# Cutting VectorE tasks into finer ones, copying high parts on ScalarE, and issuing the small loads from ScalarE

## What was changed

Five things are changed. (1) The high parts of q, of the self queries and of the context keys are written by ScalarE, in tasks of their own (q_hi, qs_hi, k_hi), between two VectorE tasks; ScalarE also copies the turned context keys out of PSUM (Kx). (2) The shift's task is cut in three (read from PSUM, and two halves of the spread), the rope task in two (read of qkv, and the rest), the split in two. (3) For the first four tiles ScalarE writes the second half of the spread and the squares for rope. (4) The assumed lengths in the planner are altered, which alters the order on all engines. (5) The 19 small loads are issued by ScalarE at its start and no longer by SyncE.

```diff
+LEAD = 4
-            add(DVE, 1800, at + 1 + 2 * n, c("k_parts", n), c("kv_read"), c("kT", 0) if n else None)
-            add(PE, (1300, 700)[n], at + 2 + 2 * n, c("kT", n), c("k_parts", n), take=U)
-            add(DVE, (1220, 370)[n], at + 2.5 + 2 * n, c("Kx", n), c("kT", n), ...
+            add(ACTE, 1000, at + 0.9 + 2 * n, c("k_hi", n), c("kv_read"), c("kT", 0) if n else None)
+            add(DVE, 1450, at + 1 + 2 * n, c("k_parts", n), c("k_hi", n))
+            add(PE, (950, 820)[n], at + 2 + 2 * n, c("kT", n), c("k_parts", n), take=U)
+            add(ACTE, (1700, 560)[n], at + 2.5 + 2 * n, c("Kx", n), c("kT", n), ...
-        add(DVE, 2650, at + 2, t("split"), t("q"), t("rstd"), old("turn_q"), free=[t("q")])
+        add(DVE, 650, at + 2, t("q_read"), t("q"), t("rstd"), old("split"), free=[t("q")])
+        add(ACTE, 800, at + 2.1, t("q_hi"), t("q_read"), old("turn_q"))
+        add(DVE, 1450, at + 2.2, t("split"), t("q_hi"))
-        add(DVE, 1150, at + 7.5, t("spread"), t("shift"), free=[t("shift")])
+        add(DVE, 260, at + 7.5, t("shift_in"), t("shift"), old("spread", 1, 1), free=[t("shift")])
+        for n in range(2):
+            add(*((ACTE, 950) if n and X < LEAD else (DVE, 530)), at + 7.55 + 0.05 * n, t("spread", n), t("shift_in"))
-        add(DVE, 3350, at + 15.5, t("rope"), t("qkv"), t("roots"), old("keys"), old("yr"), ...
+        add(DVE, 900, at + 15.5, t("qkv_in"), t("qkv"), t("roots"), old("rope"), old("yr"), ...
+        if X < LEAD:
+            add(ACTE, 480, at + 15.55, t("sq"), t("qkv_in"), old("rope"))
+        add(DVE, 2150 if X < LEAD else 2700, at + 15.6, t("rope"), t("sq") if X < LEAD else t("qkv_in"), old("keys"))
-        add(DVE, 2050, pair - 3, t("prep"), t("keys"), old("turn_qs"))
+        add(ACTE, 800, pair - 3.1, t("qs_hi"), t("keys"), old("turn_qs"))
+        add(DVE, 1450, pair - 3, t("prep"), t("qs_hi"))
-                add(PE, 530, pair, s, t("turn_qs"), t("turn_k"), take=U)
-                add(ACTE, 1000, pair + 0.3, e, s, take=EX, free=[s])
+                add(PE, 450, pair, s, t("turn_qs"), t("turn_k"), take=U)
+                add(ACTE, 1020, pair + 0.3, e, s, take=EX, free=[s])
...
@@ SyncE @@
-            for dst, src in small:
-                sp.dma_start(dst, src).then_inc(s_w, 16)
@@ ScalarE @@
+            def three_times(tok, src):
+                high = src.rearrange("p (h s d) -> p h s d", s=1, d=HD).to_broadcast([P, H, 3, HD])
+                return copy(tok[:, :, 0:3 * HD].rearrange("p h (s d) -> p h s d", d=HD), high, SCALE)
...
+            for dst, src in small:
+                act.dma_start(dst, src).then_inc(s_w, 16)
...
+                if what == "q_hi":
+                    _, rd, _, after = turn("q", 0, *at)
+                    act.wait_ge(rd, after)
+                    if X > 0:
+                        act.wait_ge(s_qx[(X - 1) % 2], 16 * ((X - 1) // 2 + 1))
+                    three_times(q_tok, qf[:]).then_inc(ev("q_hi"), 1)
+                if what == "qs_hi":
+                    act.wait_ge(ev("q_hat"), Y + 1)
+                    if Y > 0:
+                        act.wait_ge(s_qs[(Y - 1) % N_QS], 16 * ((Y - 1) // N_QS + 1))
+                    three_times(qs_tok, row(b, k, q_hat)).then_inc(ev("qs_hi"), 1)
```

More of the change, by code:

```diff
@@ L68, in ctx_of @@
         at = X_BATCH * b - 6
-        add(PE, 2600, at, c("kv"), x("load_ctx", 8 * b) if b else None, x("keys", ST * b - 5), take=U)
+        add(PE, 2850, at, c("kv"), x("load_ctx", 8 * b) if b else None, x("keys", ST * b - 5), take=U)
         add(DVE, 1270, at + 0.5, c("kv_read"), c("kv"), x("o", ST * b - ST - 1), x("k_parts", ST * (b - 1), 1), free=[c("kv")])
-        add(PE, 1200, at + 0.6, c("vr"), c("kv"), take=U)
+        add(PE, 1050, at + 0.6, c("vr"), c("kv"), take=U)
         add(DVE, 880, at + 0.7, c("vr_read"), c("vr"), x("o", ST * b - ST - 1), free=[c("vr")])
@@ L87, in cross @@
         add(POOL, 1750, at + 0.2, t("rstd"), t("stats0"), old("split", 2))
-        add(PE, 900, at + 1, t("q"), old("turn_q", 2), take=M)
-        add(DVE, 2650, at + 2, t("split"), t("q"), t("rstd"), old("turn_q"), free=[t("q")])
+        add(PE, 970, at + 1, t("q"), old("turn_q", 2), take=M)
+        add(DVE, 650, at + 2, t("q_read"), t("q"), t("rstd"), old("split"), free=[t("q")])
+        add(ACTE, 800, at + 2.1, t("q_hi"), t("q_read"), old("turn_q"))
+        add(DVE, 1450, at + 2.2, t("split"), t("q_hi"))
@@ L90, in cross @@
         add(SP, 60, at + 2.5, t("turn_q"), t("split"), old("key", 2, 2), lag=3900)
         for c in range(6):
-            add(PE, 260 if c < 5 else 100, at + 4 + c / 3, t("row", c), t("turn_q"), ("Kx", 1, 0, b), take=M)
-            add(DVE, 600 if c < 5 else 800, at + 4.5 + c / 3, t("max", c), t("row", c), old("max", 1, 5), old("shift"), free=[t("row", c)])
-        add(PE, 120, at + 7, t("shift"), t("max", 5), take=M)
-        add(DVE, 1150, at + 7.5, t("spread"), t("shift"), free=[t("shift")])
+            add(PE, 230 if c < 5 else 130, at + 4 + c / 3, t("row", c), t("turn_q"), ("Kx", 1, 0, b), take=M)
@@ L96, in cross @@
+            add(DVE, 640 if c < 5 else 850, at + 4.5 + c / 3, t("max", c), t("row", c), old("max", 1, 5), old("shift"), free=[t("row", c)])
+        add(PE, 160, at + 7, t("shift"), t("max", 5), take=M)
+        add(DVE, 260, at + 7.5, t("shift_in"), t("shift"), old("spread", 1, 1), free=[t("shift")])
+        for n in range(2):
+            add(*((ACTE, 950) if n and X < LEAD else (DVE, 530)), at + 7.55 + 0.05 * n, t("spread", n), t("shift_in"))
         for n in range(3):
-            add(PE, 600 if n < 2 else 450, at + 8 + n / 4, t("key", n), t("spread"), take=U)
@@ L98, in cross @@
-            add(ACTE, 1000 if n < 2 else 600, at + 8.2 + n / 4, t("exp_key", n), t("key", n), take=EX, free=[t("key", n)])
-        add(PE, 2300, at + 9.5, t("o"), t("exp_key", 2), ("vr_read", 0, 0, b), take=M, free=[t("exp_key", n) for n in range(3)])
+            add(PE, 480 if n < 2 else 330, at + 8 + n / 4, t("key", n), t("spread", min(n, 1)), take=U)
+            add(ACTE, 1020 if n < 2 else 600, at + 8.2 + n / 4, t("exp_key", n), t("key", n), take=EX, free=[t("key", n)])
+        add(PE, 2000, at + 9.5, t("o"), t("exp_key", 2), ("vr_read", 0, 0, b), take=M, free=[t("exp_key", n) for n in range(3)])
@@ L100, in cross @@
         add(ACTE, 600, at + 9.8, t("o_copy"), t("o"), old("o_turn"), free=[t("o")])
-        add(PE, 640, at + 10.5, t("o_turn"), t("o_copy"), take=M)
+        add(PE, 950, at + 10.5, t("o_turn"), t("o_copy"), take=M)
         add(DVE, 700, at + 11, t("on"), t("o_turn"), old("on_turn"), free=[t("o_turn")])
-        add(PE, 400, at + 11.5, t("on_turn"), t("on"), take=M)
+        add(PE, 470, at + 11.5, t("on_turn"), t("on"), take=M)
         add(ACTE, 380, at + 11.8, t("on_copy"), t("on_turn"), old("xo"), free=[t("on_turn")])
-        add(PE, 1000, at + 12.5, t("xo"), t("on_copy"), take=M)
+        add(PE, 970, at + 12.5, t("xo"), t("on_copy"), take=M)
@@ L106, in cross @@
         add(DVE, 1050, at + 13, t("x1"), t("xo"), t("rstd"), old("y0"), free=[t("xo")])
-        add(PE, 400, at + 13.5, t("x1_turn"), t("x1"), take=M)
+        add(PE, 470, at + 13.5, t("x1_turn"), t("x1"), take=M)
         add(ACTE, 380, at + 13.8, t("x1_copy"), t("x1_turn"), old("qkv"), free=[t("x1_turn")])
-        add(POOL, 1400, at + 13.6, t("roots"), t("x1"), old("rope", 2), old("yr", 2))
+        add(POOL, 1850, at + 13.6, t("roots"), t("x1"), old("rope", 2), old("yr", 2))
         add(POOL, 2000, at + 14.5, t("y0"), t("roots"))
@@ L111, in cross @@
         add(PE, 1450, at + 14.5, t("qkv"), t("x1_copy"), ("centre", 0, 0, 0), take=M)
-        add(DVE, 3350, at + 15.5, t("rope"), t("qkv"), t("roots"), old("keys"), old("yr"), x("flush", ST * (b - 1) - 1), free=[t("qkv")])
+        add(DVE, 900, at + 15.5, t("qkv_in"), t("qkv"), t("roots"), old("rope"), old("yr"), x("flush", ST * (b - 1) - 1), free=[t("qkv")])
+        if X < LEAD:
+            add(ACTE, 480, at + 15.55, t("sq"), t("qkv_in"), old("rope"))
+        add(DVE, 2150 if X < LEAD else 2700, at + 15.6, t("rope"), t("sq") if X < LEAD else t("qkv_in"), old("keys"))
@@ L113, in cross @@
         add(POOL, 4050, at + 16, t("h_rs"), t("rope"))
         add(POOL, 600, at + 17, t("yr"), t("h_rs"), t("y0"))
-        add(DVE, 2050, at + 17.5, t("keys"), t("h_rs"), old("turn_k"), ("prep", 0, k, b - 2) if b >= 2 else None)
+        add(DVE, 2300, at + 17.5, t("keys"), t("h_rs"), old("turn_k"), ("prep", 0, k, b - 2) if b >= 2 else None)
         add(SP, 60, at + 18, t("turn_k"), t("keys"), ("scores", 2 * len(PAIRS) - 1, ST - 1, b - 2) if b >= 2 else None, lag=2700)
@@ L138, in own @@
                 halves.append(e)
-            add(PE, 1100, pair + 1, v, *(("mask",) + e[1:] if PAIRS[p][1] == n else e for e in halves), old("flush") if p == FIRST[n] else None, free=halves)
+            add(PE, 1000, pair + 1, v, *(("mask",) + e[1:] if PAIRS[p][1] == n else e for e in halves), old("flush") if p == FIRST[n] else None, free=halves)
```

(91 more changed lines are left out.)

4 lines of the change are left out of this document (2 added, 2 removed).

## The computation

```python
x = x + xattn(layernorm(x), ctx)     # x: 4 x 1024 x 256, ctx: 4 x 154 x 256, 16 heads of 16
x = x + ffn_block(layernorm(x))
# xattn:     q = h Wq' + bq; k, v from ctx; softmax(q k / 4) v; then Wo' and bo
# ffn_block: rmsnorm; q (16 heads), k, v (4 heads); rope and rmsnorm of q and k;
#            causal attention over 1024 tokens; out *= sigmoid(out @ Wg + bg); x += out @ Wo + bo
#            h2 = rmsnorm(x); expert = argmax(h2 @ Wr + br)                      # 8 experts
#            y = (u1 * sigmoid(u2)) @ W2[expert] + b2, u = h2 @ W1[expert] + b1  # hidden 512
#            return x + y
```

## Baseline

| | value |
|---|---|
| time, median of 3 (lowest to highest) | 1114.85 us (1107.38 to 1114.93) |
| profiled execution, its span | 1115.88 us, 1114.2 us |
| TensorE (PE) busy | 956.4 us (86%) |
| VectorE (DVE) busy | 761.6 us (68%) |
| ScalarE (ACT) busy | 522.9 us (47%) |
| GpSimd (POOL) busy | 552.3 us (50%) |
| waits of PE from 100 to 700 us, the three longest sums | for the spread shift 10.0 us, for x1 6.0 us, for the maxima 5.2 us |
| idle of ScalarE ahead of the exponentials, whole run | 221.2 us, 104.7 of them for the self scores of PE |

### One profiled run, no edit

How to read it: one execution, slowest core, us unless ns; L and a number is a source line. 1 busy time by engine, 2 the same in 40 slices (tenths; PEclk the granted TensorE clock), 3 DMA queues, 4 the chain that set the end, 5 groups by cost and what they waited for, 6 DMA issues and landing times. The chain is left out here.

```text
span 1114.2 us, 21272 instructions
## 1 busy us (share of the span) xinstructions
PE 956.4 (86%) x6757; PEld 533.7 (48%) x6759; DVE 761.6 (68%) x1946; ACT 522.9 (47%) x721; POOL 552.3 (50%) x760
## 2 busy tenths in 40 slices
PE   3677889999798999979989998899772799999995
PEld 2454555445355444535544544444121466666663
DVE  5678998887789888779987877786317244444442
ACT  0124446666545667655566666457660222222220
POOL 3157557666566565556655655556210244434441
PEclk8688999999999999999999999899995799999998
DMA  7422433344233344323242422642707222222220
GB/s 193 105 58 53 106 73 81 68 90 82 48 89 70 67 77 77 77 48 82 62 80 60 76 58 48 167 114 52 231 10 276 87 63 68 66 71 70 61 71 29
DMA packets 194168, 93.74 MB, mean 84 GB/s; under 512 B 158048, under 2 KB 187104, under 8 KB 194048
## 3 DMA queue, kind: packets, MB, share of 16 engines
q1 hardware_dynamic: 186784, 67.83, 27.7%
q0 software_dynamic: 4992, 15.34, 4.6%
q10 hardware_dynamic: 2304, 9.44, 2.6%
HBM read 41.07 MB, written 13.76 MB: 49 GB/s over the span
## 5 line engine op out<-in xcount | busy, mean ns | idle before, releaser
L988 ACT ACTIVATE E<-ps_u 128x1024 f32<-128x1024 f32 (+1 forms) x384 | 371.9, 990 | 221.2 <-PE ps_u L846 104.7
L861 PE MATMUL ps_o<-E,Va 128*32 128x512 f32 x1152 | 158.3, 624 | 15.0 <-ACT E L988 11.9
L932 PE MATMUL ps_u<-W,E 128*128 x312 | 142.8, 601 | 0.6 <-DVE E L1365 0.6
L728 PE MATMUL ps_m<-b 128*128 128x256 f32 (+1 forms) x384 | 124.8, 449 | 15.4 <-DMA b<-in_xT 9.6
L846 PE MATMUL ps_u<-W 97*128 97x512 bf16 x396 | 120.3, 390 | 9.6 <-ACT E L988 5.6
L1164 DVE TENSOR_REDUCE mx<-ps_m 128x3 f32<-128x462 f32 x192 | 108.5, 578 | 16.6 <-PE ps_m L778 14.3
L607 POOL TENSOR_TENSOR h_rs<-safe_h_rs,minus_half 128x20 f32<-128x20 f32 x32 | 117.3, 3664 | 2.7
L728 PEld LDWEIGHTS ps_m<-b 128*128 128x128 f32 x384 | 71.3, 199 | 55.2 <-DMA b<-in_xT 9.9
L977 ACT ACTIVATE ps_u<-b 128x1024 f32 x39 | 40.0, 1028 | 122.6 <-DVE E L1376 95.4
L778 PE MATMUL ps_m<-Kx,W 96*128 96x154 bf16 x512 | 68.3, 238 | 21.4 <-issue 8.4
L932 PEld LDWEIGHTS ps_u<-W,E 128*128 128x128 f32 x312 | 57.2, 193 | 58.4 <-issue 58.4
(11 more groups left out here) (196 smaller groups left out, 1718.9 us busy)
## 6 DMA issues: line engine op xcount, KB each, us to landing
b<-in_b ACTq DMA_DIRECT2D x8, 640.0 KB, 11.1
W<-in_x SPq DMA_DIRECT2D x32, 128.0 KB, 2.8
b<-in_xT SPq DMA_DIRECT2D x32, 128.0 KB, 2.4
token_rows<-base SPq DMA_DIRECT2D x32, 128.0 KB, 1.7
token_rows<-h SPq DMA_DIRECT2D x32, 128.0 KB, 2.4
W<-in_L_ffn_W ACTq DMA_DIRECT2D x8, 512.0 KB, 4.1
W<-in_L_ffn_W SPq DMA_DIRECT2D x4, 1024.0 KB, 10.1
W<-in_L_ffn_W SPq DMA_DIRECT2D x8, 512.0 KB, 8.9
```

Of the source, the lines that this page charges most:

```text
L728: mm = pe.matmul(dst, xT_[:, k * P:(k + 1) * P], w[:, k], start=(k == 0), stop=(k == 1), skip_group_check=True)
L861: mm = pe.matmul(ps_o[32 * g:32 * g + 32, :], Va[b % 2][:, i, g], E[e][:, (g % 2) * 512:(g % 2) * 512 + 512], start=(r == FIRST[n]), stop= ...
L932: mm = pe.matmul(dst, xT[i][:, k * P:(k + 1) * P], w, start=False, stop=(k == 1), skip_group_check=True)
L988: act.activation(E[e][:, 0:width], ps_u[i][:, 0:width], ACT.Exp).then_inc(rd, 1)
```

## A guess before measuring

Ahead of 840 us PE and VectorE were taken to bound the pipeline together, with room on ScalarE. From 1114.85 us, minus 6 (start), minus 10 (steady part), plus 1 (ScalarE's copies), came about 1100 us, range 1084 to 1117.

## Measured

The edit saved 3.0% of the run time.

The kernel after takes 1079.2 us (median of four runs, 1074.79 to 1081.88) against 1114.22 us (1107.38 to 1114.93) in the same comparison: ratio 0.9696, 95% interval 0.9659 to 0.9733. That is 35.0 us less, where the prediction's sum had 15 us and its range ended at 1084 us.

What follows compares the result with a forecast made beforehand.

Steps and rivals of the forecast that it cites:

- the steady part: Pipeline after the start: VectorE relieved by ScalarE's copies, with finer tasks and truer lengths, shrinks PE's gaps; 10 us gained.
- the start: First 40 us: small loads off SyncE bring the first transposing DMA and turned keys about 10 us sooner; 6 us gained.
- With SyncE free of the small loads: At the start: transposing DMA and turned keys about 10 us sooner, less DMA competition and ScalarE's issuing; 6 us gained.
- VectorE was to be relieved of about 45 us of copies: Steady part: high parts and context keys' copies leave VectorE, 6 us per 100, its share falling from 86 to about 80%.
- PE's work was to stay and only its gaps to shrink: Steady part: 55 us of PE gaps, half for VectorE; a third to a half of that half saved, 10 us.
- ScalarE's copies among the exponentials: Steady part: about 55 us of copies on ScalarE and splits crossing engines twice take back 1 us.
- The strongest way to the other side: Waiting q_hi or qs_hi holds back exponentials and PE, 0.3 us at 64 tasks, 19 us; about 1118 us; slower by over 1%: 0.08.

## Looking back

### Why the prediction was wrong

The prediction had the sign, the place and one half of the mechanism of the steady part, with a size that was far too small; its other term, the start, did not come at all. What made the kernel faster is the rate of the pipeline, 22.85 us per tile before and 21.72 after: 35.0 us over 31 tiles. All of it takes three things together: copies moved from VectorE to ScalarE, truer assumed lengths in the planner, and finer VectorE tasks. With the copies put back on VectorE in the kernel after, the time was 1106.8 us, 27.6 us more; with the copies alone in the kernel before it was 1113.0 us, no change (ratio 0.9993, 0.9969 to 1.0017). With the truer lengths or the finer tasks beside them the copies make about 20 us (1090.9 and 1093.4 us), with both 35 us. The relief of VectorE becomes time only where the order or the cut of the tasks lets PE use it: PE waited 37.3 us for VectorE from 100 to 700 us before, 34.8 us with the copies alone, and 14.8 us after. In a table (times are medians; the pipeline is the stretch between the marks of the first and the last of the 32 tiles in the profiled execution, idle is this stretch minus busy; the last column is PE's listed waits for VectorE and its sequencer from 100 to 700 us, added up):

| kernel | time | pipeline | PE busy | PE idle | VectorE busy | PE's waits for VectorE |
|---|---|---|---|---|---|---|
| before | 1114.2 | 708.3 | 630.8 | 77.5 | 587.5 | 37.3 |
| truer lengths alone | 1101.1 | 698.4 | 624.0 | 74.4 | 592.6 | 36.2 |
| copies to ScalarE alone | 1113.0 | 708.9 | 624.5 | 84.4 | 541.5 | 34.8 |
| copies and lengths | 1090.9 | 680.7 | 619.3 | 61.4 | 540.7 | 28.9 |
| whole change without the copies | 1106.8 | 696.7 | 623.9 | 72.8 | 590.9 | 33.3 |
| whole change with the old lengths | 1093.4 | 680.7 | 614.6 | 66.1 | 543.9 | 29.8 |
| after, small loads on SyncE | 1078.4 | 667.0 | 611.2 | 55.8 | 540.4 | 14.4 |
| after | 1079.2 | 673.3 | 613.5 | 59.8 | 538.4 | 14.8 |

(The profiled execution of the whole change with the old lengths, a span of 1083.1 us, was the fastest of four, so its row flatters it.)

**With SyncE free of the small loads, the first transposing DMA and the turned keys were to come about 10 us sooner, worth 6 us.** This step failed: 0 us. The first transposing DMA went out at 29.15 us instead of 28.33 us. The first tile passed its mark at 54.5 us before and 54.7 us after, and with the small loads put back on SyncE the kernel took 1078.4 us, as good as the 1079.2 us. The prediction named what ate it, ScalarE issuing before its first high part, but priced it too low: about 15 us of issuing was expected, and it lasted to 24.2 us, with 1.28 us of table load behind it, which had been done at 0.80 us before. Every split now needs a copy of ScalarE, so the queue of loads stood in the same path on another engine. The first weights came later too: they let PE start at 7.74 us instead of 5.39 us. The Trainium skill, "DMA: Bandwidth & Descriptors", Rules for kernel authors, says that spreading transfers over the issuing engines brings no bandwidth, as they run on the same 16 DMA engines, and saves only issue time. The trace agrees: the DMA share of the first 40 us was 0.73 and is 0.70.

**VectorE was to be relieved of about 45 us of copies and fall from 86 to about 80%, and ScalarE to take on about 55 us.** The amounts were right. With the copies alone VectorE did 46.0 us less in the pipeline and ScalarE 49.0 us more; with the whole change, extra work of the first four tiles included, it is 49.1 us less (587.5 to 538.4 us) and 54.9 us more. The share fell from 82.9 to 80.0% of the pipeline; in the stretch from 500 to 600 us it is still 84.65%, as more tiles pass in it.

**PE's work was to stay and only its gaps to shrink: half of 55 us of gaps wait for VectorE, and a third to a half of that half, with the finer tasks and truer lengths, was 10 us.** This is the term that was mis-sized, 10 us for 35.0 us, and it is wrong in two ways. First, PE's idle time in the pipeline shrank by 17.7 us (77.5 to 59.8). In the prediction's own stretch, 100 to 700 us, the gaps were 57.0 us, as it said, but 37.3 us of them waited for VectorE, and 60% of these went, not a third to a half (14.8 us are left). The fraction was guessed, and the finer tasks and lengths were thrown in without a price of their own. The runs price them: the lengths alone 11 us; the copies alone nothing; both 22.5 us; the finer tasks (with the extra ScalarE work of the first four tiles) another 8 to 12 us, the two kernels differing in nothing else. Without the copies the finer tasks were no help: 1106.8 us with finer tasks and lengths (and the loads moved), against 1101.1 us with the lengths alone.

Second, PE's work does not stay. Its busy time fell by 17.3 us for the same matmuls, and that is half of the gain. The granted clock shows why for the larger part of it. Four stretches around a stall in the kernel before (PE busy us, clock, DMA share, GB/s):

```profile
332.00:336.00 4.00, 4.00 (x66) 1.00 0.33 101
336.00:340.00 4.00, 2.13 (x15) 0.97 0.00 0
340.00:344.00 4.00, 4.00 (x16) 0.60 0.00 0
344.00:348.00 4.00, 4.00 (x34) 1.00 0.11 33
```

The two gaps of the second stretch (start us, us, what, idle before and releaser); the second of them waits for VectorE's copy of the turned context keys, which the change moves to ScalarE:

```profile
337.93 0.37 PE L778 MATMUL ps_m<-Kx,W 96*128 96x154 bf16 x3 [1.12 <-DVE mx L1164]
339.05 0.61 PE L846 MATMUL ps_u<-Qs,W 97*128 97x512 bf16 x2 [0.75 <-DVE Kx L1142]
```

PE was busy 2.13 of 4 us; right behind it the clock fell to half (1.2 in place of 2.4 GHz, 0.60 on average over the next 4 us), so 4.00 us of busy time did 2.4 us of work at full clock. The stall of some 1.9 us cost another 1.6 us in this way. Over the 480 us from 200 to 680 us, before and then after:

```profile
200.00:680.00 480.00, 436.12 (x3697) 0.98 0.36 72
```

```profile
200.00:680.00 480.00, 449.56 (x3917) 1.00 0.40 78
```

The kernel after is never throttled there; outside this stretch it is (0.78 to 0.87 in each stretch of 10 us from 80 to 140 us, 0.66 from 680 to 690 us). The Trainium skill, "TensorE: Matmul & The Clock Gate", Part 1, says that the gate is set by how busy PE has been recently; these rows agree, a fall of the clock behind a stretch that was half idle, and none from 200 to 680 us in the kernel whose PE was busier. How much of the 17.3 us is the clock's is an estimate: with the pipeline cut in stretches of 4 us, and in each the busy time times what the clock lacked of full speed, it is 23.1 us before and 13.0 us after. So the clock accounts for some 10 us, and where the other 7 us come from stays open.

**ScalarE's copies among the exponentials were to cost 1 us.** The strongest way to the other side was that copies waiting on ScalarE hold back the exponentials by 0.3 us each, 19 us in all. That did not happen, but 1 us was too little: all of PE's waits for ScalarE from 100 to 700 us grew from 10.8 to 14.0 us, by 3.2 us, and ScalarE was still idle 32% of the pipeline (459.7 us busy of 673.3).

**What the copies alone do.** They took 46.0 us off VectorE, and the pipeline stayed at 708.9 us, since the engines take their tasks in a fixed order: VectorE stood 44.1 us before GpSimd's root for the second norm (16.0 us before) and 28.9 us before the scores of the maxima (14.3 us before). PE waited as long for VectorE as before, and newly 8.3 us for the turned parts of q and 8.0 us for the split context keys, both on chains that now cross to ScalarE and back. An explanation by VectorE's first wait alone was tried and fell: with GpSimd's two assumed lengths made truer the wait vanished, the wait for the maxima's scores grew from 28.2 to 50.4 us (100 to 700 us), and the time was 1107.4 us. VectorE's waits are no measure of the time: the kernel after has 46.9 us of that same wait. With TensorE's lengths instead it was 1102.2 us, with all lengths 1090.9 us. In the kernel after, GpSimd's two lengths put back cost 3.6 us, which is within the noise of the runs. So what is shown is that the relief turns into time with truer lengths or finer tasks beside it and not alone. Which single misplacements in the old order matter most stays open; the two new waits of PE, 16.3 us together, are a hint, as with all lengths truer only 1.0 us of them is left. Open too is the share of ScalarE's extra work for the first four tiles, which was never run apart from the finer tasks, and what the finer tasks do alone.

### What to carry to other kernels

Where a planner fixes each engine's order from assumed lengths, work moved off a nearly full engine may bring nothing until the plan is made again with lengths read from the trace: here the copies were worth 0 us in the old plan, 10 us with truer lengths (1101.1 to 1090.9 us), and 28 us with finer tasks as well (1106.8 to 1079.2 us). Price the plan by what the busiest engine waits for, and not by the waits of the engine that was relieved: from 100 to 700 us VectorE waited 46.9 us for the scores of the maxima in the kernel after, and 12.7 us in the slower one before. Where the granted clock falls behind a gap in PE's work, the gap costs more than its length: here 17.7 us less idle time came with 17.3 us less busy time, some 10 of them the clock's. Before moving a queue of loads to another engine, look what that engine must do first: the first tile came no sooner, as the loads had only changed the queue in which it waited.

### What the runs showed of the hardware that was not expected

The clock fell behind two gaps of 1.12 and 0.75 us, in the rows above, and in the kernel before it fell again and again through the pipeline: in stretches of 10 us its granted clock was 0.84 from 340 to 350 us and 0.83 from 390 to 400, 490 to 500, 530 to 540, 580 to 590 and 680 to 690 us. The kernel after has no such stretch between 200 and 680 us, and one of 0.66 from 680 to 690 us, behind one in which PE was busy 7.15 of 10 us.

Issuing a load is not always the 0.43 to 0.49 us that 11 of the 20 small ones took on ScalarE's queue. At the end of the list the constant rope_s took 5.33 us and the constant upper 5.06 us there (1.41 and 4.52 us on SyncE's before), so the 20 loads held the engine for 23.4 us, from 0.80 to 24.23 us. SyncE alone had issued them in 15.2 us (9.19 to 24.40 us); with two engines issuing at once, SyncE's own first loads took longer too (four loads of xb 2.97 us instead of 1.84 us).
